# First expert stage: results stored in slot order, and fetched by slot with indirect transfers when they are combined

### Which function is being tuned?

```python
# x: (32, 128, 128)
x = x + tanh(g_xattn[0]) * L0_attention(layernorm(x), ctx, ctx, mask)
x = x + tanh(g_ffn[0]) * L0_ffn(layernorm(x), Wg, W1, b1, W2, b2)      # 8 experts, top 2
x = x + tanh(g_xattn[1]) * L1_mlstm(layernorm(x), ctx, ctx, ...)
x = x + tanh(g_ffn[1]) * L1_ffn(layernorm(x), expert_tokens, ...)      # 8 experts, top 2

def L0_ffn(x, Wg, W1, b1, W2, b2):
    weights, sel = top_k(xs @ Wg, 2)
    weights = softmax(weights)
    h = relu(einsum('td,edf->etf', xs, W1) + b1)       # 128 -> 512
    out_e = einsum('etf,efd->etd', h, W2) + b2         # 512 -> 128
    return sum over the two chosen experts of weights * out_e
```

### What was edited?

The first expert stage writes its results as plain 64 KB blocks in slot order, from SyncE, and computes no list of destination rows. The slots of each token are kept, and in the combining stage GpSimd fetches the two rows of every token by slot, with two indirect transfers for each sequence, into four buffers instead of two. The second expert stage still scatters.

```diff
-    y_d = [dram(f"results{l}", ((NT + TOPK * B) * P, P)) for l in range(2)]
+    y_d = [dram("results0", (NT * P, P)), dram("results1", ((NT + TOPK * B) * P, P))]
...
+    slot = sb(keep, "slot", [P, B, 2], I32)
...
-                    ch(ts(unused[:], srcf[:], 0.0, None, ALU.is_equal))
-                    ch(tt(unused[:], unused[:], cf[:, CF_U:CF_U + NT], ALU.mult))
-                    ch(tt(unused[:], unused[:], srcf[:], ALU.add))
-                    ch(ts(unused[:], unused[:], float((NT - 1) * P), None, ALU.add))
-                    ch(v.tensor_copy(dst[:], unused[:]))
+                    if l == 1:
+                        ch(ts(unused[:], srcf[:], 0.0, None, ALU.is_equal))
+                        ch(tt(unused[:], unused[:], cf[:, CF_U:CF_U + NT], ALU.mult))
+                        ch(tt(unused[:], unused[:], srcf[:], ALU.add))
+                        ch(ts(unused[:], unused[:], float((NT - 1) * P), None, ALU.add))
+                        ch(v.tensor_copy(dst[:], unused[:]))
...
-                    skewed(NT, [(L + 2, gather), (-1, scatter)])
-                    for k in range(2):
-                        g.wait_ge(s_o[k], 16 * NT // 2)
+                    skewed(NT, [(L + 2, gather), (-1, scatter)] if l else [(L + 2, gather)])
+                    if l:
+                        for k in range(2):
+                            g.wait_ge(s_o[k], 16 * ((NT + 1 - k) // 2))
...
                     for to, frm in loads:
                         sp.dma_start(to, frm).then_inc(s_ld, 16)
+
+                    def store(i, k, h):
+                        sp.wait_ge(s_y, i + 1)
+                        sp.dma_start(y_d[0][i * P:(i + 1) * P, :], y[:, k, :]).then_inc(s_o[k], 16)
+                    if l == 0:
+                        skewed(NT, [(0, store)])
+                        for k in range(2):
+                            sp.wait_ge(s_o[k], 16 * ((NT + 1 - k) // 2))
...
-        yg = sb(st, "yg_b", [P, 2, TOPK, P])
+        yg = sb(st, "yg_b", [P, 4, TOPK, P])
...
-                def load(i, k, h):
-                    wait(sp, s["x_added"], i - 1)
-                    sp.dma_start(yg[:, k], y_d[0][bass.ds(NT * P + i * (TOPK * P), TOPK * P), :].rearrange("(n p) d -> p n d", n=TOPK)).then_inc(s_g[k], 16)
-                skewed(B, [(2, load)])
...
-                skewed(B, [(1, root)])
+                def fetch(i, k, h):
+                    wait(g, s["x_added"], i - 3)
+                    for n in range(TOPK):
+                        g.indirect_dma_start(yg[:, k, n, :], None, y_d[0], bass.IndirectOffsetOnAxis(slot[:, i, n:n + 1], axis=0)).then_inc(s_g[k], 16)
+                skewed(B, [(1, root), (4, fetch)], slots=4)
...
-                    v.wait_ge(s_g[k], 16 * (h + 1))
+                    v.wait_ge(s_g[i % 4], 32 * (i // 4 + 1))
```

More of the change, by code:

```diff
@@ L570, in route @@
             slf = t("slf", [P, B, 2])
-            slot = t("slot", [P, B, 2], I32)
             dsti = t("dsti", [P, NT], I32)
@@ L851, in build @@
         s = {n: sem(st, n + "_b") for n in names}
-        s_g = [sem(st, f"y_in{k}_b") for k in range(2)]
+        s_g = [sem(st, f"y_in{k}_b") for k in range(4)]
         with nc.Block() as block:
@@ L871, in root @@
                     mo = mvx[:, bass.ds(i, 1), :].rearrange("p a n -> p (a n)")
-                    g.tensor_tensor(mo[:, 1:2], mv[:, k, 1:2], half[:], ALU.pow)
-                    g.tensor_copy(mo[:, 0:1], mv[:, k, 0:1]).then_inc(s["rstd_ready"], 1)
-                skewed(B, [(1, root)])
+                    g.tensor_tensor(mo[:, 1:2], mv[:, k % 2, 1:2], half[:], ALU.pow)
+                    g.tensor_copy(mo[:, 0:1], mv[:, k % 2, 0:1]).then_inc(s["rstd_ready"], 1)
+                def fetch(i, k, h):
[3 more added lines that the diff above has]
+                skewed(B, [(1, root), (4, fetch)], slots=4)
             @block.vector
@@ L882, in combine @@
                     ch = Chain(v, s["norm_step"], i, 3)
-                    yield from ch.step(v.scalar_tensor_tensor(tmp[:], yg[:, k, 0, :], wv[:, 0:1], xv, ALU.mult, ALU.add))
-                    v.scalar_tensor_tensor(xv, yg[:, k, 1, :], wv[:, 1:2], tmp[:], ALU.mult, ALU.add).then_inc(s["x_added"], 1)
+                    yield from ch.step(v.scalar_tensor_tensor(tmp[:], yg[:, i % 4, 0, :], wv[:, 0:1], xv, ALU.mult, ALU.add))
+                    v.scalar_tensor_tensor(xv, yg[:, i % 4, 1, :], wv[:, 1:2], tmp[:], ALU.mult, ALU.add).then_inc(s["x_added"], 1)
                     yield
```

### Where does the old version spend its time?

The page is one execution under the profiler, slowest core; times in us unless marked ns, Lnnn a source line. Parts: engine busy times, 40 slices in busy tenths (PEclk is TensorE's granted clock), DMA queues, the critical chain, the costliest instruction groups (busy, mean ns, idle before and its releaser), DMA issues. The chain is left out here.

```text
span 1378.8 us, 31735 instructions
## 1 busy us (share of the span) xinstructions
PE 1094.0 (79%) x10571; PEld 923.5 (67%) x10571; DVE 887.4 (64%) x3477; ACT 571.2 (41%) x1457; POOL 586.4 (43%) x884
## 2 busy tenths in 40 slices
PE   3999999999237778754957777626999999999990
PEld 1566666666237777753846666416999999999990
DVE  3467777776855555535958999994554555555545
ACT  1355555555113444430127777512444444443430
POOL 3233333431246777742424555342444444444430
PEclk9999999999658999985559999856999999999995
DMA  7101010100043111125200000000000000000107
GB/s 185 46 28 31 27 32 26 33 19 10 9 169 123 49 51 47 51 48 159 70 4 8 14 16 13 19 2 16 25 26 26 25 26 26 24 27 27 24 18 185
DMA packets 77216, 60.73 MB, mean 44 GB/s; under 512 B 16416, under 2 KB 65792, under 8 KB 77056
## 3 DMA queue, kind: packets, MB, share of 16 engines
q1 hardware_dynamic: 60560, 39.79, 9.9%
q0 software_dynamic: 9216, 18.89, 4.9%
q10 hardware_dynamic: 7280, 0.03, 0.3%
HBM read 42.95 MB, written 15.73 MB: 43 GB/s over the span
## 5 line engine op out<-in xcount | busy, mean ns | idle before, releaser
L763 PE MATMUL pm_f<-in_f,w_f 128*128 128x128 f32 x3456 | 421.1, 279 | 9.5 <-ACT in_f L785 7.8
L763 PEld LDWEIGHTS pm_f<-in_f,w_f 128*128 128x128 f32 x3456 | 405.2, 195 | 16.1 <-issue 14.3
L785 ACT ACTIVATE in_f<-pm_f,b_f 128x128 f32<-128x128 f32 x864 | 246.9, 369 | 378.3 <-PE pm_f L763 378.3
L810 DVE COPY w_f<-wts 128x512 f32 x360 | 215.2, 600 | 130.4 <-issue 103.5
L739 POOL DMA_INDIRECT results<-y_f,dst x144 | 145.3, 1009 | 239.9 <-DVE y_f L818 223.2
L735 POOL DMA_INDIRECT xg_f<-normed,src x144 | 173.8, 1207 | 76.1 <-issue 41.1
L773 PE MATMUL pm_f<-w_f,in_f 128*128 128x128 f32 x1152 | 155.0, 278 | 0.9 <-DVE y_f L818 0.9
L415 DVE TENSOR_REDUCE mx<-p 128x4 f32<-128x512 f32 x128 | 86.0, 691 | 95.5 <-PE p L497 95.5
L773 PEld LDWEIGHTS pm_f<-w_f,in_f 128*128 128x128 f32 x1152 | 142.9, 195 | 1.3 <-ACT in_f L785 1.3
L818 DVE TENSOR_TENSOR y_f<-pm_f,b_f 128x128 f32<-128x128 f32 x144 | 41.3, 287 | 133.1 <-PE pm_f L773 132.5
L474 ACT ACTIVATE wts<-p 128x512 f32<-128x512 f32 x128 | 76.5, 597 | 116.2 <-PE p L529 116.2
(11 more groups left out here) (250 smaller groups left out, 2026.9 us busy)
## 6 DMA issues: line engine op xcount, KB each, us to landing
wts<-in_L_ffn_W SPq DMA_DIRECT2D x8, 1024.0 KB, 13.6
wts<-in_L_ffn_W SPq DMA_DIRECT2D x2, 2048.0 KB, 8.8
wts<-in_L_ffn_W SPq DMA_DIRECT2D x16, 256.0 KB, 6.4
normed<-xn SPq DMA_DIRECT2D x64, 64.0 KB, 1.5
yg_b<-results SPq DMA_DIRECT2D x32, 128.0 KB, 2.1
wts<-results SPq DMA_DIRECT2D x8, 512.0 KB, 7.3
xg_f<-normed,src POOLq DMA_INDIRECT x144, 2.9
results<-y_f,dst POOLq DMA_INDIRECT x144, 2.3
```

The source lines that it names most:

```text
L763: last = mm(to, wb[n][:, k, c * F + f * P:c * F + (f + 1) * P], act_in[n][:, k, c * P:(c + 1) * P], start=c == 0, stop=c == chunks - 1)
L785: last = nc.scalar.activation(act_in[n + 1][:, k, f * P:(f + 1) * P], pmm[n][:, f * P:(f + 1) * P], fn, bias=bb[n][:, k, f:f + 1])
L810: v.tensor_copy(wb[n][:, k, :], frm)
```

### How long did it take before?

| | |
|---|---|
| time, median of 3 runs | 1385.23 us (1384.15 to 1388.88) |
| profiled execution, its own time | 1380.79 us |
| its span | 1378.8 us |
| TensorE matmul busy | 1094.0 us (79%) |
| VectorE busy | 887.4 us (64%) |
| GpSimd busy | 586.4 us (43%) |
| ScalarE busy | 571.2 us (41%) |
| granted TensorE clock, mean | 0.899 |

### What did the forecast say?

GpSimd was taken to bound the expert stage before the change and the combining stage after it. The terms +41.7 - 17 - 2.5 gave +22 us, so 1407 us was expected, between 1393 and 1422 us.

### What happened to the run time?

Run time went up by 0.66%.

The changed kernel took 1393.44 us, the kernel before 1384.15 us, medians of five runs each: a ratio of 1.0066, 95% interval 1.0039 to 1.0093, so about 9 us slower. A second measurement (the last experiment) gave 1.0034, 1.0010 to 1.0057. The kernel is slower, by some 5 to 9 us, and not by the 22 us that were forecast.

The account below looks back on a forecast made before the run.

Parts of the forecast that it names:

- 41.7 us lost where results are combined: Combining stage: GpSimd becomes the bound; last combine about 122 us after the last expert result, against 80.3 us before.
- 17 us gained in the expert stage: First expert stage: scatter leaves GpSimd, recovering 17 us of the 45.1 us TensorE idled waiting for gathers.
- 2.5 us gained at small places: Outside the main terms: five routing operations dropped and a shorter last store gain 2.5 us together.
- 11 us of TensorE's waits for gathers for the start: First expert stage: 11 of TensorE's 45.1 us idle belong to the start and stay.
- some 10 us for gathers slowed by the loading of weights: First expert stage: some 10 of TensorE's 45.1 us idle come from gathers slowed by weight loads and stay.
- part of the rest to VectorE and TensorE: First expert stage: VectorE and TensorE, nearly as full as GpSimd, keep some of the remaining wait; no separate size.
- GpSimd's beat: Combining stage: 2 x 1.29 + 0.92 + about 0.15 us for waits, 3.65 us a tile.
- the start of GpSimd's queue: Combining stage: GpSimd's queue starts about 6 us in, as at the expert stage, 6.5 us behind the barrier.
- The faster outcome that the prediction named: Fetch under 0.9 us of GpSimd, issue included, and experts recovering 30 us: about 1368 us; chance of faster 0.07.
- The way round the weights: Combining stage: first combine's 23.05 us wait, mostly loads queued behind weights, is escaped; already counted in the 41.7 us.

Follow-up runs that it names:

- the last experiment: The changed kernel run once more without any edit, on another chip: 1389.6 us against 1385.28 us for the kernel before, ratio 1.0034.

### Why was the prediction wrong?

The prediction had the direction and the mechanism right, and the sum too large: it forecast a loss of 22 us (41.7 us lost where results are combined, less 17 us gained in the expert stage and 2.5 us gained at small places). The measured loss is 5 to 9 us, and the traces give the same terms as 26.3 - 18.0 - 1.1 = 7.2 us. The term that failed is the first, the combining stage. The first measured time, 1393.44 us, lies just inside the stated range of 1393 to 1422 us, but the loss is far smaller than the one forecast.

The main cause of the outcome: two fetches by slot for each sequence make GpSimd the slowest engine of the combining stage. In the middle of the stage it needs 3.19 us a sequence for two fetches and the root, where that stage ran at 1.84 us a sequence. First to last combine grew from 56.91 to 95.85 us. Against this 38.9 us stand 18.0 us that the expert stage gains without its scatter, 12.6 us by which the first combine comes sooner, and 1.1 us of routing. With the stores changed alone (a kernel that leaves out the way from slots back to tokens, and so adds the wrong rows) the time was 18.6 us shorter than before; with the fetch changed alone it was 30.7 us longer. TensorE's clock does not explain the stage: the granted clock was 0.50 (1.2 GHz) in it in both kernels, and TensorE was busy for 46.9 of the 50 us from 640 us on before, and for 46.9 of the 90 us from 610 us on after.

**The expert stage: right in size, in part by luck.** The forecast was 17 us from a GpSimd that pays for gather and scatter in turn. First to last result fell from 196.52 to 178.56 us. The way there was another in two places. The prediction kept 11 us of TensorE's waits for gathers for the start and some 10 us for gathers slowed by the loading of weights, so that at most 24 of 45.1 us could go; 32 us went, and of the 13.0 us that stayed 10.1 are the start. And it left part of the rest to VectorE and TensorE; most of what came back is a wait for ScalarE, 15.2 us (5.9 to 21.1 us), with 3.2 us, once, behind a result buffer whose plain store came back late (VectorE waited 4.4 us for it). The two errors largely cancel. The kernel before had

```profile
L763 PE MATMUL pm_f<-in_f,w_f 128*128 128x128 f32 x576 | 83.7, 291 | 7.2 <-ACT in_f L785 5.9 <-DVE b_f L812 0.7
```

and the changed kernel's timeline shows the new floor of the stage:

```profile
586.73 1.13 PE L765 MATMUL pm_f<-in_f,w_f 128*128 128x128 f32 x8 [0.32 <-ACT in_f L787]
...
587.90 1.14 ACT L787 ACTIVATE in_f<-pm_f,b_f 128x128 f32<-128x128 f32 x4 [1.31 <-PE pm_f L765]
...
589.18 1.13 PE L765 MATMUL pm_f<-in_f,w_f 128*128 128x128 f32 x8 [0.32 <-ACT in_f L787]
```

The first layer writes one PSUM tile, ScalarE empties it, and the next first layer starts 0.14 us after that: 2.45 us a tile. Whether a second PSUM tile would lower the floor was not tried.

**The combining stage: right in kind, mis-sized.** The prediction put the last combine 122 us behind the last expert result: 6 us until the first fetch, 114 us for fetches and roots, 2 us for the last rows to land. Measured were 2.93, 102.1 and 1.55 us, together 106.6 us, against 80.3 us before. So the loss was 26.3 us and not 41.7. Two sizes in it were wrong.

The first, some 12 us of the 15.4, is GpSimd's beat, its time for two fetches and one root, forecast at 3.65 us and measured at 3.19 us. The prediction took 0.3 us of issue for each fetch, the means of root and copy from a stage in which GpSimd was not the bound, and 0.15 us for waits. In the changed kernel the idle time of a sequence was 0.17 + 0.31 us in all, the root followed the second fetch at once, the copy took 0.18 us where it had taken 0.32 (why, no run shows), and there was no wait.

The second, some 3 us, is the start of GpSimd's queue. The prediction took about 6 us, from the 6.5 us of the wait at the head of the expert stage, which the profile puts down to the queue. Two lines of the timeline of the kernel before show what was in it:

```profile
395.85 0.23 DVE L701 TENSOR_TENSOR src<-src,dsti_r 128x72 int32<-128x72 int32 x1
...
397.34 1.21 POOL L735 DMA_INDIRECT xg_f<-normed,src  x1 [6.46 <-POOLq L590]
```

VectorE still worked on the routing until 396.08 us; the step from one stage to the next took only 397.34 - 396.08 = 1.26 us of the 6.46. Into the combining stage it was 2.93 us from the last result, the last store's landing included.

Of the 2.5 us at small places, the routing gave 1.1 us. The shorter last store is worth 3.9 us (with the stores changed alone the first combine stood 19.5 us behind the last result instead of 23.35), but it lies between the last result and the first fetch, and so is already in the 106.6 us. The faster outcome that the prediction named did not come: it wanted a fetch under 0.9 us, issue included, and 30 us from the expert stage; measured were 1.25 us and 18.0 us.

**Data or engine.** In the changed kernel VectorE's largest wait is for fetched rows, 25.9 us in 29 places, which looks like slow transfers. Two runs say that it is GpSimd. With the root moved to ScalarE and VectorE, and the same four buffers, GpSimd needed 2.50 us a sequence, the last combine stood 84.1 us behind the last result instead of 106.6, and the kernel took 1365.93 us, 13.0 us under the kernel before on that chip. With eight buffers instead of four the wait for rows after the first combine fell from 15.5 to 1.0 us, but the last combine still stood 108.5 us behind the last result and the kernel took 1391.84 us, 12.9 us over the kernel before: VectorE waited for roots instead (36.7 us, where it had waited 17.9). The Trainium skill, "Perfetto Trace Analysis", section "DMA Instruction — SWDGE (GPSIMD)", says that such an instruction ends in the profile when its descriptors have been generated, and not when the data have moved. The trace agrees: a fetch is busy on GpSimd for 0.97 us (median) and lands 2.5 us after its issue. By that rule the busy time of a fetch is time in which GpSimd itself works. That more buffers do not hide it is what the run with eight of them shows.

**The way round the weights.** That the first combine would no longer stand behind the second experts' weights was counted in the forecast, and it held: VectorE's wait for its first rows fell from 23.1 to 10.4 us, with the same weights in flight. Not all of that is the way round the weights: the first combine came 12.6 us sooner, and of this some 4 us came with the plain stores alone and some 9 us with the fetch alone. The Trainium skill, "DMA: Bandwidth & Descriptors", section "SWDGE vs HWDGE vs iDMA", says that descriptors made by GpSimd and by the hardware feed different queues inside a DMA engine, and that the engine takes turns between them. The trace agrees in so far as the first fetched rows were there at 608.47 us, while SyncE issued these weights from 600.05 to 613.61 us; how the turns are taken no run here shows.

### What carries over to other kernels?

An indirect transfer costs the engine that issues it: here 0.95 to 1.02 us of GpSimd (means of the groups) and 0.2 to 0.3 us before it for each 128 rows, in both stages. Moving it from one stage to another pays only where the second stage has that much of the engine free, so add up the issuer's whole beat there, its other work included, before and after. When a wait for data appears, ask whether the transfer was slow or was started late; taking work off the issuer and adding buffers tell the two apart.

### What did the runs show of the hardware?

In the first profile of the changed kernel TensorE ran the attention stage slowly for one sequence longer. Two groups of TensorE between 58 and 74 us, of the kernel before and then of the changed one (busy us, mean ns):

```profile
L528 PE MATMUL p<-qT,kT 64*128 64x128 bf16 x16 | 2.2, 219 | 0.0
```

```profile
L529 PE MATMUL p<-qT,kT 64*128 64x128 bf16 x16 | 3.7, 305 | 0.0
```

The same matmuls took 305 ns instead of 219, and the stage ended 5.9 us later. In both kernels the two sequences before (38 to 58 us) ran at 305 ns as well, and in the changed kernel's first profile a third one did. The granted clock reads 1.00 (2.4 GHz) in this stretch of both profiles, so the profile does not say why. In the later profile of the same kernel the delay was absent. An offset of 6 us between two profiles can thus lie almost wholly in a stage that nobody changed: compare stage by stage before a difference of spans is explained.
